# Scatters in batches of two, and gathers held until the run two places ahead has landed

**Profiler page.** The page is one execution under the profiler, slowest core; times in us unless marked ns, Lnnn a source line. Parts: engine busy times, 40 slices in busy tenths (PEclk is TensorE's granted clock), DMA queues, the critical chain, the costliest instruction groups (busy, mean ns, idle before and its releaser), DMA issues. The chain is left out here.

```text
span 4242.7 us, 48077 instructions
## 1 busy us (share of the span) xinstructions
PE 2596.5 (61%) x11859; PEld 1995.8 (47%) x11860; DVE 1421.7 (34%) x3597; ACT 974.0 (23%) x2337; POOL 1886.1 (44%) x1901
## 2 busy tenths in 40 slices
PE   0445545555562122011111699998999879999998
PEld 0333334334452001010000366657996668888898
DVE  5221225666521000000000244438995542222222
ACT  4555322222220000000000244430003421111122
POOL 4566655665666777777777100002000342222222
PEclk9776666777776555555555799999998889999999
DMA  6223323232222111111111000005553454444455
GB/s 188 81 85 91 91 83 95 87 89 81 85 86 64 53 53 51 42 51 51 61 42 42 22 18 18 35 18 171 146 146 116 162 152 110 112 115 118 106 147 149
DMA packets 217916, 372.79 MB, mean 88 GB/s; under 512 B 48901, under 2 KB 146542, under 8 KB 216815
## 3 DMA queue, kind: packets, MB, share of 16 engines
q0 software_dynamic: 82928, 157.51, 14.1%
q1 hardware_dynamic: 77100, 154.03, 10.9%
q10 hardware_dynamic: 57812, 60.35, 4.8%
HBM read 290.03 MB, written 81.71 MB: 88 GB/s over the span
## 5 line engine op out<-in xcount | busy, mean ns | idle before, releaser
L670 PE MATMUL psum<-arena 128*128 x1984 | 633.1, 482 | 524.0 <-issue 277.8
L340 POOL DMA_INDIRECT arena<-xn_rows,arena x784 | 747.0, 953 | 453.8 <-issue 241.3
L901 POOL DMA_INDIRECT sorted_edges<-arena x768 | 796.1, 1037 | 252.4 <-issue 252.1
L670 PEld LDWEIGHTS psum<-arena 128*128 128x128 f32 x1984 | 463.4, 244 | 693.7 <-issue 616.8
L405 ACT ACTIVATE arena<-arena 128x256 f32<-128x256 f32 x784 | 338.0, 496 | 691.8 <-DMA arena<-xn_rows,arena 619.5
L1174 PE MATMUL psum<-arena,acc 128*65 128x128 f32 x2720 | 311.8, 275 | 23.7 <-DVE arena L1327 23.7
L1100 PE MATMUL psum<-arena 128*128 128x512 f32 (+1 forms) x336 | 167.9, 654 | 249.4 <-issue 167.9
L1174 PEld LDWEIGHTS psum<-arena,acc 128*65 128x65 f32 x2720 | 295.8, 138 | 40.0 <-DVE arena L1327 31.9
L1793 PE MATMUL psum<-arena,xr 128*128 x1344 | 302.8, 383 | 12.1 <-DVE xr L2018 5.3
L1780 PE MATMUL psum<-xr 128*128 128x256 f32 x1344 | 299.6, 381 | 1.0 <-DVE xr L2012 1.0
L572 DVE TENSOR_TENSOR acc<-acc,psum 128x256 f32 x248 | 102.9, 415 | 541.8 <-remote 395.0
(11 more groups left out here) (310 smaller groups left out, 3155.1 us busy)
## 6 DMA issues: line engine op xcount, KB each, us to landing
xr<-in_f_W_dram SPq DMA_DIRECT2D x63, 1024.0 KB
acc<-sorted_edges ACTq DMA_DIRECT2D x340, 132.0 KB, 2.1
arena<-in_attr_dram SPq DMA_DIRECT2D x28, 924.0 KB
arena<-xn_rows,arena POOLq DMA_INDIRECT x784
sorted_edges<-arena POOLq DMA_INDIRECT x784
arena<-hidden_parts SPq DMA_DIRECT2D x7, 1792.0 KB, 7.1
arena<-dispatched SPq DMA_DIRECT2D x42, 265.0 KB
arena<-in_f_W_dram SPq DMA_DIRECT2D x8, 1024.0 KB
```

Source lines behind the costliest of these rows:

```text
L340: pool.indirect_dma_start(out=rows[:, c, :], out_offset=None, in_=xn_d, in_offset=bass.IndirectOffsetOnAxis(ap=idx[:, c:c + 1], axis=0)).t ...
L670: last = nc.tensor.matmul(psum[:, bank(u), 0:D], hot[:, u, c, :], rows[:, ds(slots[k] + c, 1), :].squeeze(1), start=c == 0, stop=c == RUN - 1)
L901: pool.indirect_dma_start(out=edges_d, out_offset=bass.IndirectOffsetOnAxis(ap=pos_i[:, c:c + 1], axis=0), in_=stage[:, q % 2, c % SC, :], ...
```

**Starting point.**

| what | us |
|---|---|
| median of 3 runs | 4248.87 |
| lowest and highest | 4248.61 and 4254.17 |
| the profiled execution's own time | 4244.44 |
| its span | 4242.7 |
| gathers, first and last start | 69.0 and 1264.1 |
| scatters of the second block, first and last start | 1302.8 and 2349.8 |
| first and last start of the graph products L1055 | 1316.2 and 2811.4 |

**Reference program.**

```python
# layer 1: neighbours
msgs = edge_w[:, None] * x[edge_src]
x_neigh = jax.ops.segment_sum(msgs, edge_dst, num_segments=N)
out = x @ w_self.T + x_neigh @ w_neigh.T
out = out / jnp.maximum(jnp.sqrt(jnp.sum(out * out, axis=1, keepdims=True)), EPS)
# layer 2: feed-forward with 4 small experts, two of them chosen for each node
# layer 3: edge attributes by source
sums = jax.ops.segment_sum(edge_attr, src, num_segments=n)
counts = jax.ops.segment_sum(jnp.ones(...), src, num_segments=n)
combined = jnp.concatenate([x, sums / jnp.maximum(counts, 1.0)[:, None], u_expanded], axis=1)
h = jax.nn.relu(combined @ W1 + b1)
# layer 4: feed-forward with 8 experts, two of them chosen for each node
```

**Patch.** Batches of scatters hold two columns instead of four, so that at most four are in flight. Before a run's four gathers, GpSimd waits until the gathers of the run two places before it have landed. `SPENT`, `PER_TURN` and `LANDED` are worked out from `EACH` and keep their meaning. `BEGUN` keeps its value of 16.

```diff
-EACH = 4
+EACH = 2
 PER_TURN = 2 * SC // (TURNS * EACH)
...
-BEGUN = 4 * EACH
-assert QUARTERS == 4 and QUARTERS * SC * NG == NC and 4 * SC // EACH == 28
+BEGUN = 16
+assert QUARTERS == 4 and QUARTERS * SC * NG == NC
...
                         for u in range(SLOTS):
                             if u in (0, IDX_PARTS[1]):
                                 pool.wait_ge(s_idx, it * 2 + (u > 0) + 1)
+                                alone(pool)
+                            if u >= 2 or not first:
+                                pool.wait_ge(s_gat[(u - 2) % SLOTS], it * (16 * RUN) + (16 * RUN if u >= 2 else 0))
                                 alone(pool)
                             if not first:
                                 done = pool.value_load(row_i[0:1, 3, ds((it - 1) * SLOTS + u, 1)], min_val=1, max_val=NI4 + RING)
                                 pool.wait_ge(s_mm, done)
                                 alone(pool)
```

**Estimate beforehand.** GpSimd was taken to pace the stretch, issuing a gather or scatter about every 1.27 us. 4249 + 35 (gathers) + 40 (scatters) - 136 (products done earlier) = 4188 us, between 4050 and 4330.

**After the run.** Run time stayed within half a per cent, down by 0.33%.

The kernel with the change takes 4238.67 us (median of 15 runs, 4230.15 to 4243.97), the kernel before 4249.51 us beside it: a ratio of 0.9967, 95% interval 0.9958 to 0.9976, or 11 us less. The forecast was 61 us less.

What follows compares the result with a forecast made beforehand.

Steps and rivals of the forecast that it cites:

- TensorE's delay halves with the limit: Beside the scatters: if other engines' delay halves with the limit, another 88 products finish before the scatters end, saving 136 us.
- The added instructions in the gathers cost 35 us: Gather runs: an extra wait and semaphore instruction, 0.28 us for 196 runs, 55 us, perhaps a third absorbed: plus 35 us.
- The scatters become 40 us slower: Scatter stage: a pair must land while one more is issued, about 2.5 us; sometimes binding beside attribute loads, 40 us allowed.
- The strongest way to the other side: Scatter stage: GpSimd's issuing causes delays, 136 us gain absent, pairs wait 112 us more: 4390 at worst; slower had chance 0.42.

**Why the prediction was wrong.**

**The main cause of the outcome.** The change acts on a limit, that of the scatters in flight, which hardly ever binds. Scatters land so soon that mostly two are in flight, seldom three or four, whatever the limit says: in the kernel before, with eight allowed, 756 of the 768 scatters found the data of one to three others still moving when they were issued, 711 of them of just one, and none found more. So four instead of eight stops GpSimd only 8 to 15 times in 768 scatters, for 10 to 19 us in the four traces with this limit. TensorE stays about as slow beside the scatters as before. With up to 28 in flight the kernel took the same time (ratio 0.9991, interval 0.9976 to 1.0005), and with at most two it gained 0.33%. The change itself came out at 0.9967 (0.9958 to 0.9976) in the first measurement and at 0.9993 (0.9980 to 1.0005) on another chip; the scatter part alone came out at 0.9989 and 0.9987 on two chips, the gather part alone at 1.0004. About 0.1% is what three of the four measurements with pairs of scatters agree on, and the gather part has no share in it. Why the first measurement showed 0.2% more stays open.

That the kernel came out faster at all, as the forecast had it, was luck: the one term that pointed that way came to nothing.

**Point by point.**

- *TensorE's delay halves with the limit, 88 more graph products are done beside the scatters, 136 us less.* This is the step that failed. The forecast took a spacing of 11.2 us between starts for eight scatters in a queue, since eight times 1.4 us is 11.2 us. It is four matmul records at 2.8 us each: TensorE's own starts lay 2.80 us apart. Four records took 10.5 to 11.9 us at limits of 28, 8 and 4, and at 2 as well except just behind a stop; the products done stayed at 88 for all of them. When the scatters were held back until layers 1 and 2 were done, the same four records took 1.72 us and the two layers 551 us. So the delay comes from the stream of scatters, with the attribute loads in it, and not from how many wait. It is not tied to single scatters either: before the change it lasted some 20 us beyond the last one, with no DMA at work.
- *The added instructions in the gathers cost 35 us.* With the gather wait alone the kernel took 0.04% longer (interval 0.05% less to 0.13% more), 2 us. The forecast rested on one boundary with 0.58 us of idle time and took the additional pair of instructions there for its cause. After the change that boundary has 0.62 us, and boundaries that got a pair of their own have 0.30 us, like every other gather. The pair is hidden in that gap. The trace of before had shown it: of the 28 boundaries at this place in the loop 19 had some 0.30 us.
- *The scatters become 40 us slower.* The scatter stage went from 1048.0 to 1050.4 us. The stops sum to 18.7 us, but GpSimd's own time on the scatters fell from 796 to 767 us.
- *The strongest way to the other side: delays from GpSimd's issuing, and stops of 4 us at each of 28 attribute loads, up to 4390 us.* Its first half is nearer to what was found, as the delay does not depend on the number in flight; whether the issuing causes it was not tried. The price was far off: 18.7 us of stops in all, not 112. Its terms also add up to 4396 us and, with half of the stops, to 4340 us, not to 4390 and 4320.

**Where the 0.1% comes from stays open.** A guess is that TensorE gets ahead in and behind GpSimd's stops: it has 427 to 431 records in the scatter stage in every run with pairs, 399 with a limit of 8 or 28. Some 30 records at 0.26 us, their rate with nothing beside them, are 8 us; less 2.5 us for the longer stage, about 5 us would be left, and the pairs alone measured 0.11% and 0.13% of 4270 us, 5 us. The traces do not bear it out. From the first scatter to the end of layers 1 and 2 the two executions traced with the pairs alone took 1577.6 and 1577.0 us, those with 399 records 1574.5, 1574.8 and 1578.3 us. Of the whole change the first trace is shorter there, with 1567.3 us, and the second has 1575.9 us; single scatters have 1566.0 us.

**How the profile misled.** TensorE's busy share beside the scatters is 176 us of 1048, so it looked idle and waiting for others. Its four records are drawn with 3.78 us, but the engine that needs them wakes 10.4 us after their start. In the Trainium skill, the page "Perfetto Trace Analysis", section "Tensor Engine Instruction (MATMUL, LD_WEIGHTS)", says that the end of a TensorE instruction is estimated from its size, not observed. The trace agrees: ScalarE was released 6.6 us after the drawn end.

The landing time could have been read ahead of the forecast: in the trace of before, the scatters' last data had moved by 2352.8 us, within 2 us of the end of GpSimd's last issue. In the Trainium skill, the page "DMA: Bandwidth & Descriptors", section "Anatomy of one DMA — SWDGE (gpsimd) path", puts the fixed time of such a transfer at about 2 us, most of it until the memory confirms the write. With at most two in flight, scatters mostly landed within 2.5 us of their start (0.97 us of issue and 1.57 us behind it), which is close to that.

**What to carry to other kernels.**

Before a limit on transfers in flight is changed, find out whether it binds: a named wait on the landing in the waits of the issuing engine. None was there before this change, so raising the limit could gain nothing; how far it must fall before it binds is told by the landing time, and here four in flight were seldom reached. A period that equals a multiple of another proves no queue: vary the supposed cause in both directions, or take it away. Where TensorE seems idle, take its real pace from the engine that waits for its result, and see whether work said to run beside it is overlapped at all: here giving up the whole overlap of 1048 us cost some 20 us in the one run of it.

**What the runs showed of the hardware.**

- Beside a stream of indirect scatters from SBUF to DRAM, with the attribute loads in it and the DMA engines busy for only 16 to 19% of the time, TensorE needs about 2.6 us per fp32 matmul record (399 in 1048 us), and 0.26 us without them (2147 in 551 us). The sums of layer 3, moved beside the scatters, came to 2.7 us per record (162 in 430 us).
- The slow pace is a state that outlasts the scatters: four records still took 11.1 us some 10 to 20 us after the last scatter had been issued, with no DMA at work. It can also break off beside them: behind a stop of 1.87 us four records took 3.5 us.
- The granted clock explains a part at most: 0.54 on average beside the scatters against 0.96 without, that is mostly the level of 1.2 GHz against mostly 2.4 GHz. A factor of two would turn 1.72 us for four records into 3.4 us, not into 11.2 us; the 3.5 us behind the stop were measured at a granted clock of 0.50. What holds TensorE back was not tried and stays open.
- GpSimd's own time on a scatter depends on the limit: 792 to 796 us for 768 scatters at eight, 798 at 28, 767 to 776 at four and 742 at two. With the scatters held back, and TensorE mostly still, it issued 446 of them in 571 us, 1.28 us each, against 1.36 us each beside the two layers.
